# The first layer's block-diagonal product as 32x32 tiles, with another order of work and of loads

**Trace summary.** How to read it: one execution, slowest core, us unless ns; L and a number is a source line. 1 busy time by engine, 2 the same in 40 slices (tenths; PEclk the granted TensorE clock), 3 DMA queues, 4 the chain that set the end, 5 groups by cost and what they waited for, 6 DMA issues and landing times.

```text
span 260.8 us, 5693 instructions; the slowest of 8 cores (255.0 to 260.8 us)
## 1 busy us (share of the span) xinstructions
PE 208.7 (80%) x2156; PEld 130.8 (50%) x2156; DVE 165.5 (63%) x268; ACT 133.8 (51%) x207; POOL 46.4 (18%) x30
## 2 busy tenths in 40 slices
PE   5669899999888079777686897988889959944992
PEld 5237466665666064342341334543389959911440
DVE  1258799887983575514446754866894336997643
ACT  1425387665867693618336303024599996102163
POOL 0059222093000000000000000002706400020013
PEclk9777999999999757959999579999999999995798
DMA  6995442914890000000000000000004970000013
GB/s 180 266 325 216 165 153 64 328 76 79 150 176 4 0 0 0 3 3 0 3 5 1 0 3 0 0 0 0 0 15 163 170 157 0 3 1 0 0 40 121
DMA packets 15737, 18.71 MB, mean 72 GB/s; under 512 B 9168, under 2 KB 13392, under 8 KB 14432
## 3 DMA queue, kind: packets, MB, share of 16 engines
q1 hardware_dynamic: 15712, 18.37, 25.6%
HBM read 17.25 MB, written 1.11 MB: 70 GB/s over the span
## 4 chain that ended last, share of the span: by engine, by line
PE 41%; DVE 22%; ACT 18%; issue 13%; DMA 3%; POOL 1%; DVEq 1%; ACTq 0%; POOLq 0%
PE ps L1002 41%; ACT BANDS L540 7%; ACT WORK L464 3%; DMA WORK<-xall 3%; DVE WORK L611 2%; DVE WORK L928 2%; ACT BANDS L525 2%; DVE WORK L923 2%; DVE WORK L777 2%; DVE CSUM L641 1%; DVE st L751 1%; DVE sums L816 1%; ACT R L408 1%; ACT R L459 1%; DVE LS L945 1%
## 5 line engine op out<-in xcount | busy, mean ns | idle before, releaser
L1002 PE MATMUL ps<-WORK,WT 64*64 64x512 f32 (+1 forms) x232 | 48.1, 678 | 15.9 <-DVE WORK L968 7.2
L464 ACT ACTIVATE WORK<-ps,BC 128x1024 f32<-128x1024 f32 x24 | 25.9, 1112 | 35.8 <-PE ps L1002 35.8
L1002 PE MATMUL ps<-BANDS 128*64 128x128 f32 x576 | 34.7, 279 | 4.3 <-DMA BANDS<-band 2.9
L1002 PEld LDWEIGHTS ps<-BANDS 128*64 128x64 f32 x576 | 33.6, 178 | 6.0 <-issue 5.8
L1002 PEld LDWEIGHTS ps<-WORK,WT 64*64 64x64 f32 (+1 forms) x232 | 14.5, 157 | 40.7 <-issue 40.3
L1002 PE MATMUL ps<-WORK,P 128*128 128x256 f32 x128 | 31.1, 399 | 3.0 <-ACT R L408 1.6
L1002 PEld LDWEIGHTS ps<-WORK,P 128*128 128x128 f32 x128 | 24.8, 199 | 9.0 <-issue 5.7
L408 ACT ACTIVATE R<-ps 128x1024 f32<-128x1024 f32 x15 | 15.2, 1019 | 11.8 <-PE ps L1002 11.8
L1002 PE MATMUL ps<-WORK,SHARE 128*32 128x256 f32 x256 | 18.3, 424 | 2.9 <-DMA WORK<-xall 1.8
L540 ACT ACTIVATE BANDS<-ps 64x512 f32<-64x512 f32 x32 | 19.2, 600 | 0.3
L342 POOL TENSOR_TENSOR gm<-gm,mhalf 128x1 f32<-128x1 f32 x6 | 3.3, 548 | 88.0 <-DVE gm L772 88.0
(11 more groups left out here) (139 smaller groups left out, 313.2 us busy)
## 6 DMA issues: line engine op xcount, KB each, us to landing
WORK<-xall SPq DMA_DIRECT2D x8, 1024.0 KB, 6.9
BANDS<-band SPq DMA_DIRECT2D x8, 192.0 KB, 6.4
WT<-wmats SPq DMA_DIRECT2D x1, 1344.0 KB, 11.1
BANDS<-band SPq DMA_DIRECT2D x8, 160.0 KB, 4.7
P<-p SPq DMA_DIRECT2D x1, 1024.0 KB, 13.6
BANDS<-band SPq DMA_DIRECT2D x8, 128.0 KB, 4.1
P<-grow_rows SPq DMA_DIRECT2D x2, 512.0 KB, 5.0
out<-WORK SPq DMA_DIRECT2D x4, 256.0 KB, 2.1
```

The source lines that it names most:

```text
L464: nc.scalar.activation(dst, unit(unit_of(job, s)), ACT.Silu, bias=BC[:, bias:bias + 1]).then_inc(out_of(job, s)[0], 1)
L1002: return nc.tensor.matmul(o, lhsT, rhs, start=start, stop=stop)
```

**Old kernel.**

- time, median of 3: 261.89 us (260.96 to 263.17)
- the profiled execution: 262.76 us, span 260.8 us on its slowest core
- busy over the span: PE 80%, DVE 63%, ACT 51%, POOL 18%
- first layer, to its last relu's input: 0 to 83.9 us
- first convolution of the fourth layer: starts at 189.9 us
- granted TensorE clock: 1.00 between 24 and 84 us; 0.66 to 0.77 between 6 and 24; 0.50 to 0.55 between 90 and 102
- first chunk landed: 7.7 us

**Task.**

```python
def _L0_conv_ref(A, P1, P3, gamma, beta, permutation_size1, permutation_size2, BATCH_SIZE):
    A1 = jnp.einsum('noi,bint->bont', P1, A)
    A3 = jnp.einsum('noi,bin->bon', P3, A.mean(-1))
    x = jax.nn.relu(A1 + 0.1 * A3[..., None])
    mean = x.mean(axis=(0, 2, 3), keepdims=True)
    var = x.var(axis=(0, 2, 3), keepdims=True)
    xn = (x - mean) * jax.lax.rsqrt(var + BN_EPS)
    return xn * gamma[None, :, None, None] + beta[None, :, None, None]

x = x + _L0_conv_ref(_gn(x), ...)      # 32 groups of 2 channels
x = x + _L1_conv_ref(_gn(x), ...)      # dense layers, and products over a 32x32 grid for each channel
x = x + _L2_conv_ref(_gn(x), ...)      # a convolution along the rows, with sums over rows and columns
x = x + _L3_conv_ref(_gn(x), ...)      # three depthwise convolutions (3x3, 5x5, 7x7), gates, layer norm
```

**Change tried.** Both layer matrices are stored compactly, 32 columns instead of 128, so the transfer of P13 has a quarter of the bytes. `layer0` issues 32 matmuls on 32x32 tiles in place of 8 on 128x128; its output lands with n = 4k + j on partition quarter j, so the core's own chunk is loaded once more in that order (XOWN), and the turn to channels and one statistic follow the new order. `row_factors` becomes 4 + 32 small matmuls and takes in the constant term that CTC held; the copy of its result (`factors0` on DVE) becomes `copy_rows` on ACT. The relu and its squares of a chunk are one operation each instead of two, except for the last chunk. `layer0` waits for the whole relu of the chunk before. Orders are new on PE, ACT and DVE. The clamp is another form of instruction. The second chunk's load waits for the first chunk, P13 is issued ahead of it, and the bands are issued after both 32x32 grid products of the second layer (`ein_mm`). The warm-up has 12 matmuls instead of 8.

```diff
-WARM = 8
+WARM = 12
@@ loads
             load_x(0)
+            sp.dma_start(P13[:, :, :, :], p13).then_inc(sem("p_loaded"), 16)
+            sp.wait_ge(sem("x_loaded0"), 16)
             load_x(1)
             sp.dma_start(BATCH1[:, :], batch1).then_inc(sem("b1_loaded"), 16)
-            sp.dma_start(P13[:, :, :, :], p13).then_inc(sem("p_loaded"), 16)
             for ch in range(2, NCH):
                 load_x(ch)
+            sp.dma_start(XOWN[:, :], xown).then_inc(sem("xown_loaded"), 16)
...
             sp.wait_ge(sem("bands_zeroed"), 4)
+            sp.wait_ge(sem("ein_mm"), NS)
             load_bands(0, range(CQ), "band0_loaded")
@@ GpSimd, half_squares
-                pool.wait_ge(sem("rows_ready"), ch - 3)
+                pool.wait_ge(sem("means_set"), ch - 2)
@@ ScalarE
+            def relu(ch):
+                act.wait_ge(sem("relu_mm"), ch + 1)
                 if ch > 0:
+                    act.wait_ge(sem("relu_sq"), ch)
+                nc.scalar.activation(R[:, :], ps[:, 4:8, :].rearrange("p a n -> p (a n)"), ACT.Relu,
+                                     accum_out=xs[:, 0, ch:ch + 1]).then_inc(sem("relu_done"), 1)
+            def copy_rows(ch):
+                act.wait_ge(sem("ct_mm"), ch + 1)
+                if ch >= 2:
+                    act.wait_ge(sem("relu_mm"), ch - 1)
+                nc.scalar.activation(CTB[:, ch % 2, :], ps[:, 2 + (ch + 1) % 2, 256:512], ACT.Copy
+                                     ).then_inc(sem("ctb_ready"), 1)
+            def relu_squares(ch):
+                act.wait_ge(sem("relu_done"), ch + 1)
+                if ch > 0:
+                    act.wait_ge(sem("relu_sq"), ch)
+                nc.scalar.activation(JUNK[:, :], R[:, :], ACT.Square, accum_out=xs[:, 1, ch:ch + 1]).then_inc(sem("relu_sq"), 1)
...
+            for ch in range(1, NCH - 1):
+                copy_rows(ch)
+                if ch + 2 < NCH:
+                    mean_squares(ch + 2)
+                if ch + 3 < NCH:
+                    squares(ch + 3)
+                relu(ch)
+                if ch + 2 < NCH:
+                    deviations(ch + 2)
+                relu_squares(ch)
+            copy_rows(NCH - 1)
+            last_relu()
+            last_squares(0)
+            last_squares(1)
@@ VectorE
-                TS(VAR0[:, :], VAR0[:, :], 0.0, EPS_GN, ALU.max, ALU.add).then_inc(sem("var0_ready"), 1)
+                STT(VAR0[:, :], VAR0[:, :], 0.0, eps[:, 1:2].to_broadcast([P, P]), ALU.max, ALU.add
+                    ).then_inc(sem("var0_ready"), 1)
...
-                TT(CTB[:, ch % 2, :], ps[:, 2 + (ch + 1) % 2, 256:512], CTC[:, :], ALU.add).then_inc(sem("ctb_ready"), 1)
...
+            for ch in range(1, NCH):
+                if ch + 1 < NCH:
+                    pairs(ch + 1)
+                scaled_rows(ch)
+                means(ch)
+                if ch + 1 < NCH:
+                    variances(ch + 1)
+                    clamp(ch + 1)
+                mean_sums(ch)
+                column_sums(ch)
+                normalised_sums(ch)
+                both_channels(ch)
@@ TensorE
             def layer0(ch):
                 pe.wait_ge(sem("a_ready"), ch + 1)
+                if ch >= 1:
+                    pe.wait_ge(sem("relu_done"), ch)
+                for u in range(2):
+                    for j in range(W4):
+                        for a in range(W4):
+                            last = mm(ps[quarter[j], 4 + a, 256 * u:256 * (u + 1)], P13[quarter[a], 0, 4 * u + j, :],
+                                      A(ch)[quarter[a], :, 4 * u + j, :], u == 0, False)
+                last.then_inc(sem("main_mm"), 1)
...
                 for k in range(WB):
-                    if ch >= 1 and k % 4 == 0:
-                        pe.wait_ge(sem("relu_done"), 2 * ch - 1 + k // 4)
-                    last = mm(ps[:, 4 + k // 2, 256 * (k % 2):256 * (k % 2 + 1)], P13[:, 0, k, :], A(ch)[:, :, k, :],
-                              k % 2 == 0, False)
-                last.then_inc(sem("main_mm"), 1)
...
+                for a in range(W4):
+                    mm(ps[quarter[a], bank, 256:512], PLUS[quarter[a], :],
+                       P13[quarter[a], 0, :, :].rearrange("p k n -> p (k n)"), True, False)
...
+                        last = mm(ps[quarter[a], bank, 256 + H * k:256 + H * (k + 1)],
+                                  SUMA[quarter[a], ch % 2, 32 * k:32 * (k + 1)], P13[quarter[a], 1, k, :], False, k == WB - 1)
...
             for ch in range(1, NCH):
+                layer0(ch)
+                row_factors(ch)
                 if ch + 2 < NCH:
                     means0(ch + 2)
-                layer0(ch)
+                add_rows(ch)
                 if ch + 3 < NCH:
                     for i in range(2):
                         sums0(ch + 3, i)
```

More of the change, by code:

```diff
@@ L100, in out_count, with build @@
     return users.index((job, s)) + 1
-def build(nc, xall, p13, wmats, bcols, consts, spread, batch1, bands, grow_rows, out):
+def build(nc, xall, xown, p13, wmats, bcols, consts, spread, batch1, bands, grow_rows, out):
     ctx = ExitStack()
@@ L128, in build @@
         SPREAD = sb("SPREAD", [P, HALF])
-        P13 = sb("P13", [P, 2, WB, P])
+        P13 = sb("P13", [P, 2, WB, H])
+        XOWN = sb("XOWN", [P, CHUNK])
         BATCH1 = sb("BATCH1", [P, XCH * C + 1])
@@ new lines, in relu, with last_relu @@
+                nc.scalar.activation(R[:, :], ps[:, 4:8, :].rearrange("p a n -> p (a n)"), ACT.Relu,
+                                     accum_out=xs[:, 0, ch:ch + 1]).then_inc(sem("relu_done"), 1)
+            def last_relu():
+                act.wait_ge(sem("relu_mm"), NCH)
+                act.wait_ge(sem("relu_sq"), NCH - 1)
+                nc.scalar.activation(R[:, 0:1024], unit(2), ACT.Relu,
+                                     accum_out=xs[:, 0, NCH - 1:NCH]).then_inc(sem("relu_done"), 1)
@@ new lines, in last_squares @@
+            def last_squares(u):
+                act.wait_ge(*((sem("last_relu"), 1) if u else (sem("relu_done"), NCH)))
+                act.wait_ge(sem("relu_sq"), NCH - 1 + u)
+                n = NCH - 1 + u
+                nc.scalar.activation(JUNK[:, 0:1024], R[:, 1024 * u:1024 * (u + 1)], ACT.Square,
+                                     accum_out=xs[:, 1, n:n + 1]).then_inc(sem("relu_sq"), 1)
+            def copy_rows(ch):
[4 more added lines that the diff above has]
+                                     ).then_inc(sem("ctb_ready"), 1)
@@ L428, in _ @@
+            squares(2)
             mean_squares(1)
+            squares(3)
             deviations(1)
-            squares(2)
-            squares(3)
+            copy_rows(0)
+            relu(0)
             mean_squares(2)
             deviations(2)
-            for ch in range(NCH):
-                if 0 < ch < NCH - 2:
+            relu_squares(0)
+            for ch in range(1, NCH - 1):
+                copy_rows(ch)
+                if ch + 2 < NCH:
                     mean_squares(ch + 2)
-                if ch > 0:
-                    relu_squares(ch - 1, 0)
-                if 0 < ch < NCH - 2:
+                if ch + 3 < NCH:
+                    squares(ch + 3)
+                relu(ch)
+                if ch + 2 < NCH:
@@ L667, in _ @@
             clamp(0)
-            pairs(1)
             scaled_rows(0)
             means(0)
+            pairs(1)
+            mean_sums(0)
+            column_sums(0)
+            normalised_sums(0)
+            dve.wait_ge(sem("b1_loaded"), 16)
+            both_channels(0)
             variances(1)
             clamp(1)
[L673 to L702, removed]
+            for ch in range(1, NCH):
[10 more added lines that the diff above has]
+                both_channels(ch)
             dve.wait_ge(sem("kc_loaded"), 16)
@@ L719, in _ @@
             TT(PB2[:, :], ps[:, 1, 0:1], BC[:, PB:PB + 1], ALU.add).then_inc(sem("wpc_ready"), 1)
[L723 to L727, removed]
+            half = R[:, 1024:2048]
+            dve.wait_ge(sem("relu_mm"), NCH)
+            dve.wait_ge(sem("relu_sq"), NCH - 1)
+            TS(half, unit(3), 0.0, None, ALU.max).then_inc(sem("last_relu"), 1)
             dve.wait_ge(sem("last_relu"), 1)
-            link(nc.vector.tensor_reduce(xs[:, 0, n:n + 1], half, AX.X, ALU.add))
-            dve.wait_ge(sem("relu_sq"), 2 * NCH)
+            link(nc.vector.tensor_reduce(xs[:, 0, NCH:NCH + 1], half, AX.X, ALU.add))
+            dve.wait_ge(sem("relu_sq"), NCH + 1)
             nc.vector.tensor_reduce(small[:, 0:2], xs[:, :, :], AX.X, ALU.add).then_inc(sem("bnsum_ready"), 1)
@@ L747, in residual_x @@
                 dve.wait_ge(sem("bn_applied"), 2 * s + half + 1)
+                if (s, half) == (0, 0):
+                    dve.wait_ge(sem("xown_loaded"), 16)
                 TT(v, v, o, ALU.add).then_inc(sem("x1_ready"), 1)
@@ L1048, in row_factors @@
                 pe.wait_ge(sem("var0_set"), min(ch + 2, NCH))
-                for e in range(2):
+                if ch >= 1:
```

(40 more changed lines are left out.)

69 lines of the change are left out of this document (18 added, 51 removed).

**Estimate beforehand.** TensorE set the first layer's 8.03 us chunk period; afterwards VectorE would limit it to about 7.2. The last addition would end near 74 instead of 83.9 us; taking 9 of these 10 us gave 253.0 us, between 247.5 and 259.5.

**Effect.** New time over old: 1.032, so slower.

The changed kernel takes 270.1 us (median of 4, 269.4 to 270.6) against 261.4 us: the ratio is 1.032, interval 1.027 to 1.037. The forecast was 253.0 us. Its profiled execution spans 268.7 us on the slowest core (255.5 us on the fastest), where the kernel before spans 260.8 (255.0). Some executions of either kernel run some per cent longer, with a lower granted clock on one die; the ratios leave them out.

What follows compares the result with a forecast made beforehand.

Steps and rivals of the forecast that it cites:

- The main product in 1.3 instead of 3.69 us a chunk: First layer, TensorE: the block-diagonal main product as 32 matmuls of 32x32 tiles overlaps, estimated at 1.3 us instead of 3.69.
- The rival, that only four small tiles run at once: First layer's main product: with only four small tiles at once it costs 3.4 us; time stays near 261 us.
- The row factors were to cost 0.8 us more: First layer, TensorE: the row factors, now 36 small matmuls, add about 0.8 us a chunk.
- The addition (`add_rows`) was to get 0.3 us shorter: First layer, TensorE: the four-row-group addition of a chunk loses 0.3 us.
- TensorE's 6.3 us of work a chunk: First layer: TensorE's products of a chunk, 8.12 us in all before, then need about 6.3 us.
- A period of 7.2 instead of 8.03 us: First layer's chunk period: VectorE, without the 0.42 us factor copy, limits at 7.1 us; period about 7.2 instead of 8.03.
- just under 7: First layer, ScalarE: gains the factor copy, saves fixed parts by merging halves, and stays just under 7 us a chunk.
- The first scaled copy 2.5 us earlier: Start of the first layer: the first chunk's scaled copy comes some 2.5 us earlier.
- Seven periods from a start near 15 us: First layer: seven periods from near 15 us put the last scaled copy at 65 instead of 71.6 us.
- The tail at 9 us from the last copy to the last addition: First layer's end: last copy 65, column sums near 71, last addition near 74 instead of 83.9 us; main product not behind sums.
- The bands, loaded later: Bands for the convolutions: loaded later, they still land before the convolutions at 190 us and give nothing.
- The strongest way to be slower: First-layer loop: less busy TensorE gets the lower clock, chunk costs 10 us or more, kernel about 272 us; slower 0.05.

**Why the prediction was wrong.**

The main cause of the loss is that TensorE comes late in the first layer, and that the new order has no room for it. It is late mostly by pauses in which it waits for nothing that the profile shows: 3.7 us on the mean core and up to 5.5, none in the kernel before. The step from the fifth chunk's scaled copy to the sixth's, with the pause that all cores have, alone takes 10.5 us in a loop that runs at 6.9 undisturbed. A lower clock in the tail, that is from the last scaled copy to the end of the stage (about 2.5 us), and a later second chunk (1.3 us by the loads) come on top. What shows it: with the first loads put back, the weights loaded later and TensorE kept busy in its idle time, the ratio fell from 1.032 to 1.013 while 5.0 us of pauses stayed. In that kernel the seven cores that paused in the tail needed 13.6 to 17.8 us from the last scaled copy to the last addition, and the one that did not needed 11.7. With the 32 small row-factor matmuls of a chunk also replaced by two large ones (which leave that part of the result out), the pauses fell to 1.0 us and the ratio to 1.001, the batch sums that end the stage coming 3.5 us earlier although the substitute takes TensorE longer. The clock rose with that too, so how much of the 3.5 us each of the two holds is not shown.

The loss against the kernel before and the miss of the forecast are not the same sum. By the forecast's own terms the last addition of the mean core, which has its first scaled copy at 13.6 us, ends at 73.0 us; it ended at 87.7. Of these 14.6 us (before rounding) the first two steps hold 5.9, the step with the pause 3.3 and the tail 5.3. So a kernel without pauses would still have missed 253 us: where they were down to 1.0 us, the first two steps took 9.5 and 9.4 us, the tail 11.3, and the kernel only drew level with the one before.

Point by point:

- The main product in 1.3 instead of 3.69 us a chunk: it took 1.48. The rival, that only four small tiles run at once and the product costs 3.4 us, did not come. The row factors were to cost 0.8 us more: their parts take 0.73 and 0.83 us, overlapped, instead of 0.64. Both right. The Trainium skill ("TensorE: Matmul & The Clock Gate", Part 3: Packing small matmuls — row/col tiling) says that 32x32 tiles let several matmuls run in the array at once, and this trace agrees: the same 32 matmuls took 3.66 us on the four diagonal tiles and 1.48 us on all sixteen.
- The addition (`add_rows`) was to get 0.3 us shorter: it did not (1.15 instead of 1.16 us). TensorE's 6.3 us of work a chunk were right all the same (6.37 busy).
- A period of 7.2 instead of 8.03 us, with VectorE as the limit: right where nothing disturbs it (6.90 us with the weights loaded later). In the changed kernel three of the seven steps took 7.3 to 7.7 us and the last 6.4. ScalarE's operations before were put at about 6.5 us, though the table's add up to 7.0; "just under 7" after the change held, as they add up to 6.6 in the undisturbed loop.
- The first scaled copy 2.5 us earlier: right (13.6 instead of 16.1 us on the mean core), but it gave nothing, as the copies behind it came no earlier.
- "Seven periods from a start near 15 us", the last copy at 65 us: this step failed. The seven steps took 59.7 us on the mean core instead of 50.4. The forecast took them all as equal, though before the first two took 6.8 and 8.6 us. After, they took 11.1 and 9.2 us. The second chunk's load, issued only when the first had landed, left the transfers of the slowest core at 160 GB/s between 6 and 12 us (119 to 278 over the cores, 241 to 277 before), and on slow cores ScalarE put its squares of the fourth chunk, which waited for a load until 24.6 us, ahead of the second chunk's logarithm. Without that wait of the load the two steps still took 9.6 and 9.4 us; what else holds them stays open. The step with the pause took 10.5 us.
- The tail at 9 us from the last copy to the last addition: failed. It took 14.1 us on the slowest core and 11.3 at full clock, against 12.3 before. The forecast had the last main product out of the way before the column sums ended. The row that it rested on names the relu of the chunk before, and not the column sums, as what released the product, and that stayed so: the product waits for the whole relu, which ended at 82.6 us where the column sums ended at 82.0. So only its shorter duration counts, and at half clock it and the small products behind it took longer again.
- The bands, loaded later, were to give and cost nothing: right; the convolutions wait no longer for them than before (1.9 instead of 2.9 us by the pages of the profile).
- The strongest way to be slower was named as a lower clock inside the loop, with 272 us. The clock did fall, to between 0.72 and 0.86 from 60 to 84 us, and the time is near that number, but by luck: the steps of over 10 us are the first and the one with the pause, and with the filling matmuls the clock was back at 0.93 to 1.00 there and the ratio still 1.026. A pause of TensorE was in no term of the sum and in no rival.

The pauses are waits for instructions, as far as the traces can show it. They fall in the middle of a product, with every operand there. In the traces of the changed kernel and of six variants with its order there are 76 pauses of 1 us or more up to 96 us. All stand at a few fixed places of TensorE's stream: in the changed kernel at the recorded matmuls 210, 827 and 1323 (all eight cores at 827), in variants also at 581, 703 and 1197, and at 574 and 695 where a chunk has fewer row-factor matmuls. That is 121 to 126 matmuls, or three times as many, apart. And each ended 0.9 to 1.6 us after a block of the instruction queue had landed. TensorE's stream has 2,980 recorded matmuls instead of 2,156, and that queue moved 24 blocks instead of 17. The Trainium skill ("Runtime: NRT & Kernel Launch", Instruction fetch mechanics) says that the sequencer fetches its stream in blocks of 256 instructions over a DMA queue of its own, and that this is mostly hidden. The spacing agrees, about 124 recorded matmuls and as many weight loads; hidden it is in the kernel before and not in the changed one.

What makes a block late is shown only in part. Data transfers have to do with the long pauses: 25 of the 28 pauses of 2.5 us or more follow 1.5 us in which these transfers held the DMA engines at 60% or more, which only 227 of the 608 instruction blocks between 18 and 90 us do. With the weights moved, the pause at the fifth chunk left and others came where the weights now load. Pauses of up to 1.9 us came with idle queues as well. The added 1 MB load and 130 recorded matmuls a chunk in the old order made none; 126 in the new order still had 3.2 us. So neither the number of instructions nor the transfer is enough alone; the pauses need the new order. A likely reason is its bursts: main product and row factors issue 136 recorded matmuls, more than a block, within 2.4 us (51.25 to 53.69), about the time that a block needs from the start of its transfer until TensorE goes on (1 us and 0.9 to 1.6 us more). That was not tried by itself.

**What to carry to other kernels.**

When a product is made two or three times shorter, look for the cycle that it closes with its readers: here relu, product, factors, copy, addition and the next relu fill 6.66 of 6.90 us in the undisturbed loop, so that every delay of TensorE counts, while the longer product before had TensorE itself as the steady limit at full clock. Many small matmuls can be free (32 instead of 8 cost nothing in the old order), yet look in the trace for idle time of TensorE released by "issue" inside a product, on every core, since the slowest one sets the time, and compare its end with the landing of the instruction queue's blocks. Before a load is made to wait for another, check that the first one would land earlier for it.

**What the runs showed of the hardware that was not expected.**

- TensorE stood still inside a product, with its operands there and no wait in the profile, for up to 4.5 us at a time; one pause stood at the same matmuls on all eight cores of the changed kernel but for different times (2.1 to 4.0 us). Each pause of 1 us or more ended 0.9 to 1.6 us after a block of instructions had landed, in the changed kernel and six variants of it. The spread of the cores grew with it: the stage ended between 84.9 and 87.8 us before, between 86.4 and 94.3 after.
- A 1 MB load alone with 0.25 MB behind it landed hardly earlier than with over 2 MB behind it: ScalarE's first operation on the first chunk started at 7.3 us after and 7.4 us before on the mean core.
- A pause of TensorE of 4.0 us was followed by a lower granted clock: 1.00 before it and 0.50 between 1.7 and 5.7 us behind its end, on one core of the kernel with the first loads put back, the weights loaded later and the idle-time matmuls.
- Full-array matmuls that only fill idle time shortened the critical tail by 2.5 us through the clock, although two groups of four of them (1.99 us a group at full clock) were added to TensorE's stream.
